# Attention stage: the softmax's last multiplication moved from VectorE to GpSimd, with the order of GpSimd's queue rewritten around it

### Which function is being tuned?

```python
h = h + _L0_ffn_ref(_layernorm(h, axis=-1), ...)   # y is gathered, times gates, added to h
h = h + _L1_attn_ref(_layernorm(h, axis=-1), ...)  # the grouped attention

def _L1_attn_ref(x, Wq, Wk, Wo):                   # H = 10 heads, G = 4 groups of C = 32 rows
    Q = jnp.einsum('bsd,hde->hbse', x, Wq)
    K = jnp.einsum('bsd,hde->hbse', x, Wk)
    Qg = Q.reshape(H, B, G, C, D)
    KVg = jnp.roll(K.reshape(H, B, G, C, D), shift=-1, axis=2)
    S_ = jnp.einsum('hbgqd,hbgkd->hbgqk', Qg, KVg)
    P = jax.nn.softmax(S_, axis=-1)
    O = jnp.einsum('hbgqk,hbgkd->hbgqd', P, KVg)
    out = O.reshape(H, B, S, D).transpose(1, 2, 0, 3).reshape(B, S, H * D)
    return jnp.einsum('bsk,dk->bsd', out, Wo)
```

### What does the change do?

DVE's `weigh` ends with the reciprocal. The multiplication of the exponentials by the inverted sums is done by POOL (`normal`), and the transpose is a step of its own on DVE (`turn`), behind `add_experts` for the odd half and behind `finish` for the even half. POOL's queue is reordered: the gather is split into `ask` (the 8 DMAs) and `tell` (the wait for their landing and the signal to DVE); ask 1 and tell 1 stand ahead of root 0, ask 2 and tell 2 ahead of root 1; then in chunk c come normal(2c + 1), root(c + 2), normal(2c + 2), ask(c + 3), tell(c + 3).

```diff
--- before.py
+++ after.py
@@ -1584,6 +1584,8 @@
         scored = sem("group_scored")
         shifted = sem("shifted")
         exped = sem("group_exped")
+        inverted = sem("sums_inverted")
+        softened = sem("softened")
         weighed = sem("weighed")
         mixed = sem("mixed")
         rs_copied = sem("rs_copied")
@@ -1592,7 +1594,7 @@
         final = sem("group_final")
         first_banks = [0, 4, 5, 6, 7]
         soft = Steps(S, sem("soften_steps"), 1)
-        weigh_st = Steps(S, sem("weigh_steps"), 3)
+        weigh_st = Steps(S, sem("weigh_steps"), 1)
         prep_st = Steps(S, sem("add_steps"), 13)
         x_st = Steps(S, sem("prepare_steps"), 2)
         fin_st = Steps(S, sem("finish_steps"), 11)
@@ -1617,12 +1619,13 @@
                 do = weigh_st.do
                 dve.wait_ge(exped, n + 1)
                 do(V.reduce_sum(sums[:, p, :, :], ex[:, p, :, :, :], AX.X))
-                do(V.reciprocal(sums[:, p, :, :], sums[:, p, :, :]))
-                do(V.tensor_tensor(ex[:, p, :, :, :], ex[:, p, :, :, :],
-                                   bc(sums[:, p, :, :].unsqueeze(3), [128, 2, UH, GC]), ALU.mult))
+                V.reciprocal(sums[:, p, :, :], sums[:, p, :, :]).then_inc(inverted, 1)
+                weigh_st.end()
+
+            def turn(n, p):
+                dve.wait_ge(softened, n + 1)
                 V.transpose(pT[:, p, :, :, :].rearrange("p a u k -> p (a u k)"),
                             ex[:, p, :, :, :].rearrange("p a u k -> p (a u k)")).then_inc(weighed, 1)
-                weigh_st.end()
 
             def add_experts(c):
 
@@ -1680,6 +1683,7 @@
                 weigh(c * 2 + 1, 1)
                 if has_second(c):
                     add_experts(c + 2)
+                turn(c * 2 + 1, 1)
                 if after:
                     soften(c * 2 + 2, 0)
                 if has_second(c):
@@ -1688,6 +1692,8 @@
                     weigh(c * 2 + 2, 0)
                 if before:
                     finish(c - 1)
+                if after:
+                    turn(c * 2 + 2, 0)
 
             V.memset(x3T[D:128, 0, :, :], 0.0).then_inc(zeroed, 1)
             V.memset(x3T[0:D, 1, :, :], 0.0).then_inc(zeroed, 1)
@@ -1697,35 +1703,53 @@
             soften(0, 0)
             weigh(0, 0)
             add_experts(1)
+            turn(0, 0)
             prepare(1, 1, False)
             all_chunks(dve, chunk)
             finish(NCH - 1)
 
         @block.gpsimd
         def _(pool):
-            def gather(c):
+            def root(c):
+                prep_st.after(pool, "variance", c)
+                nc.gpsimd.tensor_tensor(dev[:, :], dev[:, :], power[:, :], ALU.pow).then_inc(rooted, 1)
+
+            def normal(n):
+                pool.wait_ge(inverted, n + 1)
+                p = n % 2
+                nc.gpsimd.tensor_tensor(ex[:, p, :, :, :], ex[:, p, :, :, :],
+                                        bc(sums[:, p, :, :].unsqueeze(3), [128, 2, UH, GC]), ALU.mult).then_inc(softened, 1)
+
+            def ask(c):
                 for b in range(c * CH, (c + 1) * CH):
                     for j in range(2):
                         nc.gpsimd.indirect_dma_start(yg[:, j, b, :], None, A["slot_y"],
                                                      bass.IndirectOffsetOnAxis(ap=S.slot_u[:, j, b:b + 1], axis=0)
                                                      ).then_inc(gathered, 16)
+
+            def tell(c):
                 pool.wait_ge(gathered, 16 * 2 * CH * (c + 1))
                 pool.sem_inc(ready, 1)
 
-            def root(c):
-                prep_st.after(pool, "variance", c)
-                nc.gpsimd.tensor_tensor(dev[:, :], dev[:, :], power[:, :], ALU.pow).then_inc(rooted, 1)
-
-            gather(0)
+            ask(0)
+            tell(0)
             pool.wait_ge(zeroed, 3)
+            ask(1)
+            tell(1)
             root(0)
-            gather(1)
+            normal(0)
+            ask(2)
+            tell(2)
             root(1)
-            gather(2)
-            for c in range(2, NCH):
+            for c in range(NCH):
+                normal(2 * c + 1)
+                if c + 2 < NCH:
+                    root(c + 2)
                 if c + 1 < NCH:
-                    gather(c + 1)
-                root(c)
+                    normal(2 * c + 2)
+                if c + 3 < NCH:
+                    ask(c + 3)
+                    tell(c + 3)
 
         @block.tensor
         def _(pe):
```

### What did one profiled run look like?

The page is one execution under the profiler, slowest core; times in us unless marked ns, Lnnn a source line. Parts: engine busy times, 40 slices in busy tenths (PEclk is TensorE's granted clock), DMA queues, the critical chain, the costliest instruction groups (busy, mean ns, idle before and its releaser), DMA issues. The chain is left out here.

```text
span 899.7 us, 12241 instructions
## 1 busy us (share of the span) xinstructions
PE 585.2 (65%) x4059; PEld 415.3 (46%) x4060; DVE 504.3 (56%) x1713; ACT 241.8 (27%) x402; POOL 264.0 (29%) x371
## 2 busy tenths in 40 slices
PE   0796899400089656255019993466778776999998
PEld 0465365300077544044009993223444344777776
DVE  5795223399826779852014552355777753666564
ACT  0221122570011111011003441233444433443433
POOL 1120100386533200277733444356451000000000
PEclk9999999755568855555558997668998985999999
DMA  3260000000000081000014551001000000000000
GB/s 147 40 213 1 0 1 1 0 0 0 0 1 1 1 164 26 8 25 26 26 34 94 116 117 42 12 16 21 16 17 5 1 1 1 7 7 8 12 7 12
DMA packets 57413, 27.61 MB, mean 31 GB/s; under 512 B 47591, under 2 KB 54471, under 8 KB 56583
## 3 DMA queue, kind: packets, MB, share of 16 engines
q1 hardware_dynamic: 36360, 18.45, 8.2%
q10 hardware_dynamic: 16896, 4.20, 2.1%
q0 software_dynamic: 4096, 4.20, 1.8%
HBM read 15.29 MB, written 11.54 MB: 30 GB/s over the span
## 5 line engine op out<-in xcount | busy, mean ns | idle before, releaser
L2003 DVE SCALAR_TENSOR_TENSOR acc<-banks,share,acc 128x64 f32<-128x64 f32 x256 | 55.0, 278 | 46.9 <-PE banks L2087 44.5
L2087 PEld LDWEIGHTS banks<-w,hid 128*128 128x128 f32 x512 | 65.4, 192 | 23.4 <-issue 22.8
L1303 POOL DMA_INDIRECT slot_x<-xn,slot_u x64 | 63.8, 997 | 41.1 <-DVE before L1253 21.9
L1709 POOL DMA_INDIRECT yg<-slot_y,slot_u x64 | 62.9, 982 | 30.0 <-issue 18.2
L2078 PE MATMUL banks<-x4T,w 128*128 128x512 f32 x128 | 69.7, 640 | 0.0
L2139 ACT ACTIVATE hid<-banks,b 128x512 f32<-128x512 f32 x64 | 43.8, 686 | 72.7 <-PE banks L2078 72.7
L2087 PE MATMUL banks<-w,hid 128*128 128x64 f32 x512 | 63.1, 269 | 0.0
L1029 PE MATMUL banks<-ident,qk_rows 128*128 128x128 f32 x64 | 10.9, 327 | 76.5 <-POOL qk_rows L1001 76.5
L1750 PE MATMUL banks<-x3T,qkT 128*128 128x512 f32 x80 | 51.7, 742 | 11.0 <-ACT yk L1858 8.1
L1427 PE MATMUL banks<-ident,xs 128*64 128x128 f32 x128 | 18.3, 291 | 48.2 <-DVE xsT L1512 48.2
L1525 POOL COPY w1e<-w 65x128 f32 x128 | 31.2, 289 | 53.2 <-PE banks L1436 39.9
(11 more groups left out here) (374 smaller groups left out, 1388.2 us busy)
## 6 DMA issues: line engine op xcount, KB each, us to landing
slot_x<-zeros SPq DMA_DIRECT2D x4, 1024.0 KB, 7.6
xs<-slot_x SPq DMA_DIRECT2D x32, 128.0 KB, 2.3
slot_y<-ys ACTq DMA_DIRECT2D x32, 128.0 KB, 2.0
x_bc<-in_x SPq DMA_DIRECT2D x1, 2048.0 KB
w<-in_w SPq DMA_DIRECT2D x1, 2048.0 KB
idx_bc<-idx_scratch SPq DMA_DIRECT2D x1, 1024.0 KB, 4.2
slot_x<-xn,slot_u POOLq DMA_INDIRECT x64, 2.1
yg<-slot_y,slot_u POOLq DMA_INDIRECT x64, 2.4
```

The lines of the kernel that those rows point to most:

```text
L1303: nc.gpsimd.indirect_dma_start(A["slot_x"], bass.IndirectOffsetOnAxis(ap=S.slot_u[:, c, b:b + 1], axis=0), S.xn[:, b, :], None).then_inc(s ...
L1709: nc.gpsimd.indirect_dma_start(yg[:, j, b, :], None, A["slot_y"], bass.IndirectOffsetOnAxis(ap=S.slot_u[:, j, b:b + 1], axis=0)).then_inc( ...
L2003: add_st.done(V.scalar_tensor_tensor(acc[:, r, k, :], S.ps[4 + e % 4][:, D * k:D * k + D], share[:, r, k, e:e + 1], acc[:, r, k, :], ALU.m ...
L2087: last = M(S.ps[4 + e % 4][:, D * k:D * k + D], hid[:, e % 4, T * k:T * k + T], S.w2_1[:, e, :], start=True, stop=True)
```

### How long did it take before?

| | value |
|---|---|
| time, median of 3 | 900.48 us |
| profiled execution: its own time, its span | 901.61 us, 899.7 us |
| busy over the span: PE, DVE, ACT, POOL | 65%, 56%, 27%, 29% |
| grouped stage, from its first memset to its last copy | 550.7 to 748.9 us |
| mean of one on DVE, 128x640: maximum, subtraction, sum, multiplication, transpose | 822, 824, 820, 825, 845 ns |
| reciprocal, 128x20, on DVE | 278 ns |
| DVE's `add_experts`, first start to last end (chunk 0) | 562.57 to 565.50 us |
| DVE idle ahead of L1659 (`prepare`) for POOL's root, longest | 6.2 us |
| PE idle ahead of L1741 (`turn_x`) for the addition of `finish`, L1672 | 2.45 us in each of five chunks |
| POOL's one gather DMA (L1709), mean, and the idle time behind it | 982 ns, 0.3 us |

### What did the forecast say?

The prediction took steady chunks as bound by a loop through DVE and PE, 19.56 us each. It summed 11.7 (late start), 8.7 (longer loop through POOL) and 2 (late first gather) to 22 us slower: 922.5 us, between 914 and 929.

### Did it help?

The edit cost 2.0% of the run time.

The changed kernel takes 917.88 us (median of 4 runs, 916.88 to 920.47) against 900.07 us of the kernel before on the same chips: 17.8 us slower, ratio 1.0201 (95% interval 1.0184 to 1.0218). The profiled execution has a span of 915.4 us against 899.7.

A forecast was written before the change was run, and what follows sets the result against it.

The forecast's parts named there:

- late roots: Start of the stage: root 0 waits for the second gather, 8.7 us late; root 1 for the third, 17.8 us late.
- the ring: Steady chunks: loop through POOL's multiplication and next gather takes 21.3 us against 19.56; five chunks pay 1.75 us each, 8.7 us.
- 6.2 us for root 2: Start: root 2 no longer stands behind the fourth gather, giving back prepare's 6.2 us wait and leaving about 11.7 us.
- 2 for a late first gather: Start of the loop through POOL: its first gather starts late, adding some 2 us more.
- 17.8 less 6.2: Start: root 1's forecast lateness of 17.8 us, less the 6.2 us wait given back at root 2; about 11.7 us left.
- the three terms 11.7, 8.7 and 2: Forecast loss: 11.7 us late start, 8.7 us for five chunks of the longer loop, 2 us for its late first gather.
- The last two chunks: End of the stage: the last two chunks win and lose about 1 us, which cancels.
- the freed DVE time: Steady chunks on DVE: multiplication and transpose, 1.7 us, leave the path ahead of finish, worth about 1 us a chunk.

### Why was the prediction right?

The forecast was 922.5 us in 914 to 929, slower with 94%; the measured time is 917.88 us. The direction, the range and the two mechanisms named (late roots, a ring through POOL) held. Several terms were mis-sized, and that the ring's length came out to a tenth is partly luck. By the traces the loss is smaller than by the medians: the spans of the two profiled executions differ by 15.7 us, as the one of the kernel before (901.61 us) was above its median.

- **The main cause of the slowdown is the order of POOL's queue around its blocking waits for the gathers, not the moved multiplication.** Most of it falls at the start of the stage: with roots 0 and 1 alone put back ahead of the gathers, the changed kernel took 903.94 us, 13.9 us less of the 17.8. With the whole new order but the multiplication left on DVE, the kernel still took 912.75 us, 12.4 us more than before. The move has its part in the longer chunks: with it they take 21.2 to 21.6 us, and with the same order and the multiplication left on DVE 19.1 to 19.8, behind one of 20.5. In the trace of the changed kernel 11.0 us of loss are there by n = 4, 7.4 us more come in the four turns of the ring to n = 12, and the end gives back 2.35.
- **The late start.** The prediction put root 0 at 574.3 us and root 1 at 606.4, behind a gather's eight DMAs and their landing. They came at 573.46 and 603.49. The second came 2.9 us before its forecast: the multiplication on POOL took 1.31 us there and not 1.7, the first `add_experts` started 1.06 us earlier in this execution, and the first ten keys took 6.17 us instead of the 7.47 of the kernel before, as they ran at the lower clock for a shorter part. The prediction gave back 6.2 us for root 2, which no longer waits behind a gather; it did. What it had wrong was the state at n = 4: it expected about 15.4 us of loss there (11.7, the first turn of the ring, and 2 for a late first gather), and the trace shows 11.0. Of these 4.4 us, 2.9 are the earlier root 1; the 2 us for a late first gather show nowhere, as the turn from n = 2 to n = 4 took 21.24 us, no longer than the later ones.
- **The ring.** This is the loop that the change closes through POOL: its multiplication, the eight DMAs asked behind it, their landing, `add_experts`, transpose, and the next maximum to reciprocal. The forecast was 21.3 us a chunk, and the trace shows 21.2 to 21.6. Terms in it were wrong and cancelled: the multiplication took 1.26 us instead of the estimated 1.7 (a straight line through a row of 512 columns at 1394 ns was too dear), the DMAs 9.8 instead of 10.1 and the waits between engines about 0.2 instead of 0.5, and `add_experts` took 4.0 us instead of 2.9. The 19.56 us set against it is one chunk; the four from n = 4 to n = 12 took 19.08 to 19.74, so the loss was 1.85 us a turn where the forecast had 1.75. With the late start repaired, four turns of the ring lost 8.3 us against the kernel before.
- **Roundings in the sum.** 17.8 less 6.2 is 11.6 and not 11.7, and the three terms 11.7, 8.7 and 2 make 22.4, which was taken as 22. Neither matters here.
- **Why `add_experts` grew.** The prediction had no term for this, and put the step at 2.9 us. Its two multiplications by the gates took 0.72 us together before and 1.83 us where POOL multiplies at the same time; the row below is for that line in the changed kernel, shortest, median and longest in ns. The Trainium skill ("SBUF — State Buffer", "SBUF: two separate sides") says that a DVE operation with two inputs in SBUF and a GpSimd operation that reads SBUF exclude each other for a whole instruction. The trace agrees: of the two beside POOL's product at 679.49 us, the first takes 0.42 us and POOL's product 1.45 instead of 1.26, and the second takes 1.49 and ends 0.27 us behind POOL's. The addition of `finish`, with one input in PSUM, stays at 0.36 us beside a POOL product.

```profile
L1637 DVE TENSOR_TENSOR yg<-yg,gates x16: 360/426/1489, 561.5 to 722.4; 128x256 f32<-128x256 f32 x16
```

- **The last two chunks.** The prediction let their gain and loss cancel. They have no gather to ask, and gained: 17.92 us instead of 19.01 for one, and 20.53 instead of 21.79 us from the last even maximum to the next stage, 2.35 us together. With the 4.4 us too much at n = 4 these are 6.8 us, against 0.4 us too little for the four turns between; that is the whole difference between the 22.4 us of the terms and the 16.1 us that the trace shows at the next stage.
- **The gain of the move is small, and was masked.** The prediction valued the freed DVE time at about 1 us a chunk. From even to odd maximum a chunk fell from 7.1 to 6.1 us. With roots early and the gather asked ahead of the even multiplication, and PE's gaps filled with unread products in both kernels, the kernel took 891.31 us with the move and 897.10 us without: a gain of 5.8 us, with chunks of 18.2 against 19.1 us. Not all of it need be the multiplication's, since root 2 also comes earlier there. The fillings differ too (7 unread products a chunk with the move, 11 without). Without the unread products the gain was gone: 905.09 us with the move, 900.34 us without. Part of that is PE's clock, part the first turn: asking chunk 3's DMAs ahead of the multiplication of n = 2 held that multiplication back by 3.4 us, and n = 4 came 4.2 us later than with the roots alone put back.
- **What opening the ring gives back depends on PE's clock.** Opening it alone, by asking the next gather ahead of the even multiplication, took the kernel from 917.88 to 915.63 us, since the keys then ran at 1.2 GHz in part of each chunk (granted clock 0.76 over 14.4 us). Opening it and filling PE's gaps gave 902.55 us. Against the kernel before on the same chips that is 15.3 us slower without the unread products and 1.6 us with them, late start included. How much of this is the ring's and how much the unread products' own isn't separated; a filling of the same kind gave the kernel before 3.8 us, and the changed kernel itself was not run with one. The late start's 13.9 us and the ring's 8.3 us don't add up to the 17.8, because the kernel before has losses of its own, which the repaired order lacks (by n = 4 the changed kernel with its roots put back is 5.1 us ahead).

### What carries over to other kernels?

An engine that takes on work for the inner loop must not block on a transfer ahead of it: put a gather's issue where the queue has slack, and its wait behind everything that others need sooner, and look at the start of the stage by itself. Add up the new ring through all engines, term by term, before counting what the relieved engine saves; here it went from a loop through PE of 19.1 to 19.7 us to one through POOL of 21.2 to 21.6. When a repair that the waits confirm gives back little, look at the granted clock by stretches before doubting the repair.

### What did the runs show of the hardware that was not expected?

- Removing a wait made PE slower. With POOL's gather asked ahead of the even multiplication, PE's granted clock was 1.00 over the even half and 0.76 over the odd half of each steady chunk (five alike, 20.5 us each), though PE stood still for no longer than 1.75 us at a time and was busy 12.1 of those 14.4 us. Ten more unread product instructions in that gap and four in another brought the keys back from 2.08 to 1.13 us and took 13.1 us off the kernel. Which of the two fillings did it was not tried.
- A filling of the same kind took 3.8 us off the kernel before (900.91 to 897.10 us). There PE had stood still for 2.45 us ahead of `turn_x`, and in one chunk the projection behind that gap had taken 2.24 us; filled, it took 1.31, as in the row below from that run.

```profile
653.87 1.31 PE L1795 MATMUL banks<-rs,wv 128*64 128x128 f32 x20
```

- A 128x640 multiplication in float32 took 1.26 us on POOL against 0.825 on DVE, a ratio of 1.5. The Trainium skill ("GPSIMD Engine Reference", "4.1 Engine selection") puts GpSimd at about twice DVE's time for two inputs; in this trace it is 1.5 times.
